# Norms on ScalarE, weight splits in quarters, smaller first transfers and a new instruction order in an audio tower kernel

### What does this kernel compute?

```python
# token embedding
x = layer_norm(x.reshape(64, 15, 1024), g1, b1, 1e-6)
h = layer_norm(x @ W + b, g2, b2, 1e-6)              # W: 1024 x 512
# linear attention, 16 heads of 32, over the 15 patches of a sequence
a = norm(h)                                          # (a - mean) / sqrt(var + 1e-5)
q, k, v = elu(a @ Wq.T) + 1, elu(a @ Wk.T) + 1, a @ Wv.T
out = (q @ (k.T @ v)) / (q @ k.sum(tokens) + 1e-6)
h = h + out @ Wo.T
# top-1 mixture of 8 experts, capacity 150 tokens each
t = norm(h)
expert = argmax(t @ gate.T); weight = softmax(t @ gate.T)
h = h + weight * (gelu(t[expert's tokens] @ wi[expert]) @ wout[expert])
```

### What does the change do?

- The four norms of each tile, (x - mean) * r, which VectorE made (for five tiles of `x`, GpSimd), become one ScalarE activation x * r + (-mean * r), with scale and bias per row. VectorE makes r and -mean * r in steps of their own (`x_rec`, `h_rec`, `a_rec`, `t_rec`).
- The remainders `w_lo` of wv, wk, wq and wo, one GpSimd instruction of 128 x 2048 each, become four of 128 x 512.
- The identity and one column travel alone (`first`, 128 x 129) ahead of the other constants, which go behind the third weight transfer. g2, b2 and b go as one row of 1536 values, and TensorE spreads it over 120 rows (steps `gb`, `bias_sum`) where a DMA wrote a broadcast before; ScalarE copies the result (`gb_copy`, `bias_add`).
- The softmax difference (`near`) is a step of its own, ahead of `weigh`.
- All planned times are new.

The core of the diff (other planned times, memory placement and the raised semaphore counts of `w_lo` left out):

```diff
-X_NORM_DVE = (0, 1, 2)
 PLAN = {
...
-    "x_stats": (5.5, 13.6, 20.2, 26.9, 44.7, 53.2, 69.3, 86.2,),
+    "x_stats": (5.00, 13.52, 20.40, 28.41, 38.72, 53.39, 63.44, 65.23,),
-    "x_norm": (9.8, 18.8, 25.4, 35.8, 49.8, 60.0, 72.5, 91.8,),
+    "x_norm": (11.99, 19.08, 28.78, 31.69, 47.16, 57.00, 68.42, 70.25,),
-    "x_turn": (13.6, 14.0, 20.5, 20.9, 31.8, 38.1, 41.3, 47.6, 63.1, 63.5, 80.7, 81.1, 105.5, 111.3, 122.2, 123.2,),
+    "x_turn": (
+        13.54, 13.90, 22.93, 23.29, 32.27, 32.63, 34.77, 41.03, 49.43, 49.79, 58.92, 59.28, 74.28, 74.64, 99.02,
+        100.72,
+    ),
-    "embed": (21.7, 32.6, 42.1, 51.5, 66.6, 98.2, 114.5, 126.4,),
+    "embed": (17.39, 26.73, 35.49, 43.89, 53.38, 62.87, 93.48, 107.16,),
-    "h_norm": (32.5, 43.0, 56.1, 60.1, 75.2, 109.5, 123.7, 135.0,),
+    "h_norm": (28.09, 38.98, 48.35, 54.28, 64.39, 73.80, 108.06, 117.02,),
-    "w_hi": (18.0, 23.0, 28.8, 40.0,),
+    "w_hi": (20.27, 26.10, 34.46, 42.57,),
-    "dispatch": (222.6, 231.1, 238.0,),
+    "dispatch": (214.07, 219.47, 222.81,),
...
@@ -381,11 +402,12 @@
             sp.dma_start(xt[:, 0], x_t[0]).then_inc(x_in[0], 16)
             sp.dma_start(vec[:], cols).then_inc(vec_in, 16)
             load_w(0)
-            sp.dma_start(cst[:], consts).then_inc(c_in, 16)
+            sp.dma_start(fst[:], first).then_inc(fst_in, 16)
+            sp.dma_start(gb[:], g2b2b).then_inc(gb_in, 16)
             load_w(1)
             sp.dma_start(xt[:, 1], x_t[1]).then_inc(x_in[1], 16)
-            sp.dma_start(bcst[:], g2b2b.partition_broadcast(TT)).then_inc(bcst_in, 16)
             load_w(2)
+            sp.dma_start(cst[:], consts).then_inc(c_in, 16)
             sp.dma_start(gsb[:], gate.rearrange("(k p) e -> p k e", p=P)).then_inc(gate_in, 16)
             for t in range(2, NT):
                 sp.wait_ge(xT_ps, 2 * (t - 1))
@@ -397,7 +419,7 @@
                         sp.wait_ge(wt_lo, KC * (n - 2))
                         sp.wait_ge(bias_ps, 1)
                     else:
-                        sp.wait_ge(w_lo, 1)
+                        sp.wait_ge(w_lo, KC)
                     load_w(n)
             sp.wait_ge(z_set, 1)
             z = h2[0:CH, NT - 3:NT].rearrange("p c d -> p (c d)")[:, 0:2 * C2]
@@ -447,24 +469,20 @@
             nc.gpsimd.memset(h2[:, NT - 3:NT], 0.0).then_inc(z_set, 1)
             for step, i in schedule:
-                if step == "x_norm" and i not in X_NORM_DVE:
-
-                    pool.wait_ge(x_rec, i + 1)
-                    nc.gpsimd.tensor_scalar(xt[:, i % 2], xt[:, i % 2], mv[:, 0, i, 0:1], rstd[:, 0, i:i + 1],
-                                            ALU.subtract, ALU.mult).then_inc(x_norm, 1)
-                elif step == "h_affine":
+                if step == "h_affine":
                     pool.wait_ge(h_norm, i + 1)
                     if i == 0:
-                        pool.wait_ge(bcst_in, 16)
+                        pool.wait_ge(gb_sb, 2)
                     nc.gpsimd.tensor_tensor(h2[:, i], h2[:, i], bcst[:, 0], ALU.mult).then_inc(h_mul, 1)
                     pool.wait_ge(h_mul, i + 1)
                     nc.gpsimd.tensor_tensor(h2[:, i], h2[:, i], bcst[:, 1], ALU.add).then_inc(h_rdy, 1)
                 elif step == "w_lo":
-                    pool.wait_ge(w_hi, i + 1)
-                    nc.gpsimd.tensor_tensor(split_to[i][1][:], raw[(i + 2) % 3][:], split_to[i][0][:].bitcast(F32),
-                                            ALU.subtract).then_inc(w_lo, 1)
+                    n, k = i // KC, i % KC
+                    pool.wait_ge(w_hi, n + 1)
+                    nc.gpsimd.tensor_tensor(split_to[n][1][:, k], raw[(n + 2) % 3][:, k],
+                                            split_to[n][0][:, k].bitcast(F32), ALU.subtract).then_inc(w_lo, 1)
                 elif step == "kq":
                     g, m = i // KC, i % KC
@@ -533,6 +551,11 @@
                 act.wait_ge(mv_rdy[r], t + 1)
                 nc.scalar.activation(std[:, r, t:t + 1], mv[:, r, t, 1:2], ACT.Sqrt).then_inc(std_rdy[r], 1)
+            def normed(r, t, dst, src):
+
+                act.wait_ge(rec_rdy[r], t + 1)
+                return nc.scalar.activation(dst, src, ACT.Identity, bias=nbias[:, r, t:t + 1], scale=rstd[:, r, t:t + 1])
+
             for step, i in schedule:
                 if step == "wt_hi":
@@ -544,8 +567,28 @@
                     act.wait_ge(w_in[i + 2], 16)
                     nc.scalar.activation(split_to[i][0][:], raw[(i + 2) % 3][:], ACT.Copy).then_inc(w_hi, 1)
+                elif step == "bias_add":
+                    act.wait_ge(bias_sum, 1)
+                    nc.scalar.activation(bcst[:, 2], ps_p[0:TT, bank["bias_sum", i]], ACT.Copy).then_inc(bias_sb, 1)
+                elif step == "gb_copy":
+                    act.wait_ge(gb_ps, i + 1)
+                    nc.scalar.activation(bcst[:, i], ps_p[0:TT, bank["gb", i]], ACT.Copy).then_inc(gb_sb, 1)
                 elif step == "x_root":
                     root(0, i)
+                elif step == "x_norm":
+                    normed(0, i, xt[:, i % 2], xt[:, i % 2]).then_inc(x_norm, 1)
+                elif step == "h_norm":
+                    normed(1, i, h2[:, i], h2[:, i]).then_inc(h_norm, 1)
+                elif step == "a_norm":
+                    if i >= 1:
+                        act.wait_ge(aT_ps, i)
+                    normed(2, i, an[:], h2[:, i]).then_inc(a_norm, 1)
+                elif step == "t_norm":
+                    if i == 0:
+                        act.wait_ge(aT_ps, NT)
+                    if i == HALF - 1:
+                        act.wait_ge(den_ps, 2)
+                    normed(3, i, rows[:, i, 0:C], h2[:, i]).then_inc(t_norm, 1)
                 elif step == "h_root":
                     root(1, i)
                 elif step == "a_root":
@@ -660,11 +703,12 @@
                 st.done(nc.vector.bn_aggr(mv[:, r, t], stats[:, r, 0:n].rearrange("p a b -> p (a b)")))
                 nc.vector.tensor_scalar(mv[:, r, t, 1:2], mv[:, r, t, 1:2], eps, None, ALU.add).then_inc(mv_rdy[r], 1)
-            def normed(r, t, dst, src):
+            def reciprocals(r, t):
+
                 dve.wait_ge(std_rdy[r], t + 1)
                 st.done(nc.vector.reciprocal(rstd[:, r, t:t + 1], std[:, r, t:t + 1]))
-                return nc.vector.tensor_scalar(dst, src, mv[:, r, t, 0:1], rstd[:, r, t:t + 1],
-                                               ALU.subtract, ALU.mult)
+                nc.vector.scalar_tensor_tensor(nbias[:, r, t:t + 1], mv[:, r, t, 0:1], -1.0, rstd[:, r, t:t + 1],
+                                               ALU.mult, ALU.mult).then_inc(rec_rdy[r], 1)
             def rest(lo, src, hi):
@@ -677,21 +721,17 @@
                     dve.wait_ge(vec_in, 16)
                     nc.vector.scalar_tensor_tensor(wtok[1][:, i], raw[i // KC][:, i % KC], vec[:, i:i + 1],
                                                    wtok[0][:, i].bitcast(F32), ALU.mult, ALU.subtract).then_inc(wt_lo, 1)
-                elif step == "bias_add":
-
-                    dve.wait_ge(bias_sum, 1)
-                    dve.wait_ge(bcst_in, 16)
-                    nc.vector.tensor_tensor(bcst[:, 2], bcst[:, 2], ps_p[0:TT, bank["bias_sum", 0]], ALU.add).then_inc(bias_sb, 1)
                 elif step == "x_stats":
                     dve.wait_ge(x_in[i % 2], 16 * (i // 2 + 1))
                     moments(0, i, xt[:, i % 2], EPS_TOK)
                 elif step == "x_rec":
-                    dve.wait_ge(std_rdy[0], i + 1)
-                    nc.vector.reciprocal(rstd[:, 0, i:i + 1], std[:, 0, i:i + 1]).then_inc(x_rec, 1)
-                elif step == "x_norm" and i in X_NORM_DVE:
-                    dve.wait_ge(x_rec, i + 1)
-                    nc.vector.tensor_scalar(xt[:, i % 2], xt[:, i % 2], mv[:, 0, i, 0:1], rstd[:, 0, i:i + 1],
-                                            ALU.subtract, ALU.mult).then_inc(x_norm, 1)
+                    reciprocals(0, i)
+                elif step == "h_rec":
+                    reciprocals(1, i)
+                elif step == "a_rec":
+                    reciprocals(2, i)
+                elif step == "t_rec":
+                    reciprocals(3, i)
                 elif step == "xT_lo":
                     dve.wait_ge(xT_hi, i + 1)
                     part = [w[:, KC * (i % 2):KC * (i % 2 + 1)].rearrange("p k t -> p (k t)") for w in xT]
@@ -926,14 +957,21 @@
                                      raw[b][:, k], b == 0, b == 1)
                     ins.then_inc(bias_ps, 1)
                 elif step == "bias_sum":
-                    pe.wait_ge(c_in, 16)
+                    pe.wait_ge(fst_in, 16)
+                    pe.wait_ge(gb_in, 16)
                     pe.wait_ge(bias_mid, 1)
                     free(before, (step, i))
-                    mm(ps_p[0:TT, bank[step, i]], cst[:, CO_QSUM:CO_QSUM + 1].to_broadcast([P, TT]), part[:],
-                       True, True).then_inc(bias_sum, 1)
```

(118 more changed lines are left out.)

90 lines of the change are left out of this document (14 added, 76 removed).

### Where does the old version spend its time?

How to read it: one execution, slowest core, us unless ns; L and a number is a source line. 1 busy time by engine, 2 the same in 40 slices (tenths; PEclk the granted TensorE clock), 3 DMA queues, 4 the chain that set the end, 5 groups by cost and what they waited for, 6 DMA issues and landing times.

```text
span 497.5 us, 8019 instructions
## 1 busy us (share of the span) xinstructions
PE 439.6 (88%) x3263; PEld 373.7 (75%) x3263; DVE 280.7 (56%) x551; ACT 196.4 (39%) x335; POOL 112.1 (23%) x84
## 2 busy tenths in 40 slices
PE   1556829999999999999799999999999999999992
PEld 0234617788677886888798898979899898997971
DVE  3478496654867548887526346363635437246360
ACT  3332211275321433213337254373735347154460
POOL 1063677325222010002420005403030020301001
PEclk9976858999999999998999999999999999999997
DMA  8942410153000002994489999999999599560000
GB/s 253 224 114 85 125 40 0 41 152 87 0 1 2 1 0 74 388 379 151 146 249 368 384 370 382 369 386 377 372 339 356 178 336 373 186 232 3 18 0 26
DMA packets 46259, 94.13 MB, mean 189 GB/s; under 512 B 3408, under 2 KB 3426, under 8 KB 46218
## 3 DMA queue, kind: packets, MB, share of 16 engines
q1 hardware_dynamic: 42636, 85.23, 50.6%
q0 software_dynamic: 2592, 6.47, 3.9%
q10 hardware_dynamic: 990, 1.84, 1.3%
HBM read 83.30 MB, written 10.99 MB: 190 GB/s over the span
## 4 chain that ended last, share of the span: by engine, by line
PE 79%; DVE 10%; DMA 6%; issue 2%; ACT 1%; SPq 0%; POOL 0%; DVEq 0%; POOLq 0%; ACTq 0%
PE ps_s L900 30%; PE ps_p L900 26%; PE ps_t L900 20%; DMA raw<-in_w_tok 3%; DVE stats L658 2%; DMA xt<-in_x 2%; DMA raw<-in_wo 1%; DVE wtok_lo L678 1%; DVE dsb L736 1%; PE ps_t L941 1%; DVE h L666 1%; PE ps_t L1028 1%; PE ps_p L1070 1%; DVE h L705 1%; PE ps_t L957 1%
## 5 line engine op out<-in xcount | busy, mean ns | idle before, releaser
L900 PE MATMUL ps_s<-xTe,ring 128*128 128x150 f32 x1024 | 134.5, 291 | 3.3 <-issue 2.4
L900 PEld LDWEIGHTS ps_s<-xTe,ring 128*128 128x128 f32 x1024 | 131.7, 189 | 5.7 <-issue 5.7
L671 DVE TENSOR_TENSOR wout_lo<-ring,wout_hi 128x512 fp32r<-128x512 f32 x128 | 84.2, 687 | 23.4 <-ACT wout_hi L623 22.8
L623 ACT ACTIVATE wout_hi<-ring 128x512 fp32r<-128x512 f32 x128 | 78.6, 626 | 6.3 <-PE ps_t L900 2.7
L633 ACT ACTIVATE hmT<-ps_s 128x600 f32<-128x600 f32 x32 | 21.5, 671 | 111.4 <-PE ps_s L900 111.4
L671 DVE TENSOR_TENSOR hm_lo<-hmT,hm_hi 128x512 fp32r<-128x512 f32 x32 | 22.1, 690 | 71.7 <-ACT hm_hi L627 71.7
L900 PE MATMUL ps_t<-wout_hi,hm_hi 128*128 128x512 f32 x128 | 51.6, 403 | 0.5 <-DVE wout_lo L671 0.5
L900 PE MATMUL ps_t<-wout_lo,hm_hi 128*128 128x512 f32 x128 | 50.0, 391 | 0.0
L900 PE MATMUL ps_t<-wout_hi,hm_lo 128*128 128x512 f32 x128 | 50.0, 391 | 0.0
L518 POOL DMA_INDIRECT out<-eorow,to_idx x8 | 8.1, 1014 | 153.0 <-DVE eorow L879 152.7
L900 PE MATMUL ps_p<-wtok_hi,xT_hi 128*120 128x512 f32 x64 | 28.9, 451 | 6.6 <-DVE wtok_lo L678 6.6
(11 more groups left out here) (153 smaller groups left out, 718.6 us busy)
## 6 DMA issues: line engine op xcount, KB each, us to landing
ring<-in_wi SPq DMA_DIRECT2D x32, 1024.0 KB, 14.8
ring<-in_wout SPq DMA_DIRECT2D x32, 1024.0 KB, 15.5
xt<-in_x SPq DMA_DIRECT2D x8, 480.0 KB, 4.5
xs_rows<-h SPq DMA_DIRECT2D x8, 301.2 KB, 5.4
raw<-in_w_tok SPq DMA_DIRECT2D x2, 1024.0 KB, 10.5
out<-h SPq DMA_DIRECT2D x8, 240.0 KB, 8.5
h_rows<-h SPq DMA_DIRECT2D x8, 240.0 KB, 8.4
xrow<-xs_rows ACTq DMA_DIRECT2D x6, 300.0 KB, 7.7
```

The lines of the kernel that those rows point to most:

```text
L623: nc.scalar.activation(wouts[0][:, n % WB], ring[s][:, n % 4], ACT.Copy).then_inc(wo_hi, 1)
L671: return nc.vector.tensor_tensor(lo, src, hi.bitcast(F32), ALU.subtract)
L900: return nc.tensor.matmul(o, a, b, start=first, stop=last, **kw)
```

### How fast was the old version?

| what | value |
|---|---|
| median of 3 runs | 499.99 us (497.6 to 500.09) |
| the profiled execution, its own time | 499.31 us |
| its span in the trace | 497.5 us |
| TensorE matmul busy | 439.6 us, 88% |
| VectorE busy | 280.7 us, 56% |
| ScalarE busy | 196.4 us, 39% |
| GpSimd busy | 112.1 us, 23% |
| moved by DMA | 94.13 MB, mean 189 GB/s |

### Faster or slower?

Change in run time: -5.0%.

The changed kernel takes 472.97 us (median of 4 runs, 471.15 to 478.12) beside 498.8 us for the kernel before on the same chips. The ratio is 0.950, with a 95% interval of 0.9415 to 0.9586: about 25 us less. The profiled execution has a span of 469.9 us (497.5 before).

What follows compares the result with a forecast made beforehand. The prediction held no engine full where the change acts, with TensorE idle some 42 us of the first 87. Gains of 4 + 6 + 6 + 1 = 17 us took 500 to 483 us, 8 times in 10 between 475 and 491.

Steps and rivals of the forecast that it cites:

- What is gained in the front reaches the end: Expert stage behind the front: full of TensorE work and untouched, so what the front gains should reach the end; no separate size.
- The first transfers: Early DMA queue: constants of about 0.5 MB and a 0.74 MB broadcast delay the second tile of x; 4 us.
- VectorE held up beside GpSimd: Front: VectorE is held up while GpSimd works; two chain holes of about 4 us each, less small new steps; 6 us.
- ScalarE standing before the copy of wo: Front: in-order ScalarE waits for wo's DMA (7.00 us), VectorE and TensorE behind it; the later copy gains 6 us.
- A warmer clock: Front, where TensorE's granted clock drops to 0.6: a warmer clock adds perhaps 1 us of gain.
- The strongest way to a slower kernel: Early tiles: ScalarE holds norms behind copies awaiting transfers, some 2.5 us each for eight tiles; 503 us; slower by over 0.5%: 0.03.

### Why the prediction had the direction right and fell short in size

The change removes 25 us because it removes idle time of TensorE in the front on two sides at once: the order in which the engines take up their work, and the work with which GpSimd and VectorE held each other up. Neither side does much alone. The kernel before with only the new planned times took 491.9 us (ratio 0.988), and the changed code with the old planned times 491.4 us (0.986), 6 us each, while both together took 473.0 us (0.950). In between lies a ladder of about equal steps: the new order 0.988; with the norms of x taken off GpSimd 0.975; with splits in quarters and the small first transfers as well, but all norms on VectorE, 0.963; with the norms on ScalarE 0.950. Each step is near 1.3% or 6 us, and the intervals reach 0.5 to 0.9% to either side; those of the last two just touch. So in the new order the moved work and the transfers together are worth 18.9 us (491.9 to 473.0), and with the new code the new order is worth 18.4 us (491.4 to 473.0): the two can't be added up as if each had a price of its own.

The prediction added up 4 + 6 + 6 + 1 = 17 us and gave 483 us. Point by point:

- **What is gained in the front reaches the end.** Right. The expert stage began 25.9 us earlier and kept its length within 1.7 us.
- **The first transfers were counted at 4 us.** Too much. They are a broadcast of 0.74 MB and 0.42 MB of constants (the prediction had about 0.5 MB). TensorE's wait for the embedding weight fell by 2.1 us (13.5 to 11.4), and with the old transfers put back alone the kernel took 474.3 us, 1.3 us more and within the noise. The reading behind the term had the wrong tile: what landed at 27.4 us was the third tile of x, not the second. Its transfer started at 19.2 us, after the first tile had been turned, and took 8.18 us, while that of wv was still on its way until 25.0 us. That the early transfers held it up is right: in the changed kernel it starts at 17.0 us and VectorE takes the tile up at 21.6 us without a wait, but with the old transfers put back VectorE stands until 26.2 us for it and TensorE waits 5.0 us behind. What was wrong is that this time reaches the end: the expert stage began only 2.0 us later. VectorE had the second tile at 17.65 us, and has it at 15.58 us now.
- **VectorE held up beside GpSimd was counted at 6 us.** This is the step that failed; its mechanism was right and its size was not. It took the two longest lines of one chain of waits, about 4 us each, and subtracted new small steps. TensorE's own waits that hang on it were four: 6.6 us for `wtok_lo`, 3.1 us for a norm of x on VectorE, 3.1 us for `xT_lo`, 2.5 us for a norm of x on GpSimd. They sum to 15.3 us, and 1.8 and 0.7 us are left, so 12.8 us of waiting went where 6 us were counted. Not all of it is GpSimd's doing. The first wait for `wtok_lo`, 3.4 us, also stood behind the late third tile of x, and the changed code in the old order has no wait for `wtok_lo` but still one of 4.2 us for a norm of x and 4.1 us for `xT_lo`: those go only when the order changes too. That the moved work is worth far more than 6 us in the new order is shown by the times: with the new order alone the kernel took 491.9 us, with the moved work and the new transfers as well 473.0 us, and the transfers are some 1 to 2 us of the difference by the run that put them back. A chain shows one path only; where two engines hold each other up, the waits next to the path are waits too.
- **ScalarE standing before the copy of wo was counted at 6 us.** Right as a mechanism. With the copy's place alone moved in the kernel before, the time fell from 498.1 to 492.2 us. In the full change TensorE's wait there fell by 9.4 us (10.9 to 1.5): the copy now runs at 43.5 us instead of 59.1 us, and ScalarE has no idle time ahead of it. A new wait of 3.3 us, for the zero fill ahead of the sixth tile's `h2`, took some of it back.
- **A warmer clock was counted at 1 us.** Too little. TensorE's busy time fell by 3.1 us in the whole front, although six new matmuls, which spread g2, b2 and b, were busy for 3.1 us. From 20 to 80 us the granted clock was 0.72 before and is 0.95 (the lowest digit of the page's slices before was 5, where the prediction read 6); the three products of the embedding went from 84.7 to 76.5 us busy. Later stretches gave a part back (0.97 from 80 to 221 us, where it had been 1.00).
- **The strongest way to a slower kernel was that norms on ScalarE stand behind copies that wait for transfers, 503 us.** It did not happen in the new order: ScalarE waits 2.6 us in all for the bias of the norms of x and stands for no weight transfer after 20 us. In the old order with the new code a part of it does happen: ScalarE stands 6.5 us for the transfer of wo, with a norm of h behind it, and TensorE waits 4.2 us for a norm of x that stood behind the spread of a row and the copy of wv. So the new order keeps this cost away.

By the waits of the first 110 us the terms are 2.1 + 12.8 + 9.4 - 3.3 = 21.0 us. The idle time of the whole front fell by 22.9 us, and with 3.1 us of busy time the sum is 26.0 us, where the prediction had 17. How much of the third step of the ladder belongs to the quarters and how much to the transfers is not settled: with whole splits alone put back the kernel took 480.4 us, but its profiled execution had lost 5.4 of its 9.0 us before the first split ran, where TensorE was at its slow pace until 26.6 us instead of 19.9 us. Why it was so in that execution stays open.

### What carries over to other kernels?

Where instructions of an engine are taken in a planned order, test a new order and new placement of the work apart and together: here each gave 6 us alone and 25 us together, so a test of one alone would have undersold both. To size such a change, list what the bound engine waited for and add up all the waits that the change touches, then add the clock that the idle time had cost; the longest pieces of the chain gave too little here. Such a list sizes the whole change and does not divide it between its parts. An instruction that is slower on its new engine (811 against 547 ns) can still pay when the old engine was held up. Look then at what stands ahead of it on the new engine: in the old order a norm of x stood behind a wait for TensorE and the copy of wv, and TensorE waited 4.2 us for it.

### What did the runs show of the hardware?

Which VectorE instructions GpSimd holds up depends on their operands. Beside the GpSimd split of 4.53 us at 33.35 us of the kernel before, two `wtok_lo` steps, which read two tensors in SBUF, took 5.69 us where a free one takes 0.74 us. A norm of h, with one such tensor and two operands per row, took 4.54 us beside the split of 4.60 us at 45.47 us. `nbias`, one value per row and also two SBUF tensors, ranged from 158 to 1154 ns in the kernel with quarters and up to 3204 ns in the one with whole splits. In the changed kernel the reciprocal of the same size right ahead of it never took more than 168 ns, and `xT_lo`, which reads PSUM and SBUF, never more than 658 ns. The Trainium skill, page "SBUF — State Buffer", section "SBUF: two separate sides", states that VectorE instructions in a two-port mode or with two SBUF inputs share a port pair with GpSimd as an exclusive lock for a whole instruction; the traces agree, down to an instruction of 159 ns that waited 3.0 us.

The cost of operands per row on ScalarE can be read off instructions of 512 values per row from SBUF to SBUF: the plain copy `wout_hi` took 626 ns, `wtok_hi` with a scale per row 712 ns, and a norm of h with scale and bias per row 808 ns, which is 86 and 96 ns for one more each time. The Trainium skill, page "ScalarE: Activation LUTs", section "What ACT_TABLE_LOAD costs", gives about 93 ns for each such operand; an estimate by that page is 186 ns for two, and the traces agree with 182 ns. The types written differ (fp32r by the two copies, f32 by the norm), and no run takes that apart.

Where TensorE has only just started, the profile's granted clock does not show how fast it runs. In the execution with whole splits the row for 22 to 26 us reads 1.00, while matmuls of 128x512 took 630 ns and started 0.43 us apart until 26.6 us; from then on they took 395 ns and started 0.23 us apart, the same as in the stretches where the changed kernel's row reads 1.00. So where two starts are compared, look at the duration of one matmul and not at the clock's row alone:

```profile
22.00:26.00 4.00, 4.00 (x8) 1.00 0.57 219
...
25.73 0.63 PE L932 MATMUL ps_p<-wtok_hi,xT_lo 128*120 128x512 f32 x1
...
27.22 0.39 PE L932 MATMUL ps_p<-wtok_hi,xT_hi 128*120 128x512 f32 x1
```
